# x in a load of its own, and its transposes ahead of the centring of the query weights

### What does this kernel compute?

```
x  [16, 128, 128]    ctx [16, 128, 128]    mask [16, 1, 128, 128]
q = layernorm(x) @ Wq.T + bq        v = ctx @ Wv.T + bv        k = ctx @ Wk.T + bk
scores = q . v / sqrt(8), masked;   attn = softmax(scores);    a = attn . k
x1 = x + tanh(g_xattn) * (a @ Wo.T + bo)
x2 = x1 + tanh(g_ffn) * (routed experts (2 of 8, squared relu) + shared expert)(layernorm(x1))
```

### What does the change do?

x^T moves out of the first load into a tile and a load of its own (128 KB), issued first. The second load holds the query weights and the small columns (80 KB). Masks, context and output weights follow as before. Both transposes of x wait for the first load only and stand ahead of the centring, where the second had stood behind it. Six warm-up matmuls instead of seven.

```diff
--- before.py
+++ after.py
@@ -36,7 +36,7 @@
 SCORE_SCALE = float(HEAD_DIM) ** -0.5
 MASKED = -(2.0 ** 100)
 LOWEST = -3.0e38
-WARM_UP = 7
+WARM_UP = 6
 REPEATS = P // EXPERTS
 BANK = 512
 DIAG = P + HEAD_DIM
@@ -58,14 +58,14 @@
 
 
 
-XQ_COLS, XQ_WIDTH = columns((("x_t", LOCAL * P), ("wq", P), ("bq", 1), ("bv", 2), ("bv_scale", 2), ("v_scale", 2), ("bk", 1),
+XQ_COLS, XQ_WIDTH = columns((("wq", P), ("bq", 1), ("bv", 2), ("bv_scale", 2), ("v_scale", 2), ("bk", 1),
                              ("bo", 1), ("gates", 2), ("heads", IN_GROUP), ("heads_max", IN_GROUP), ("pad", 13)))
 CV_COLS, CV_WIDTH = columns((("ctx", LOCAL * P), ("wv", P)))
 OUT_COLS, OUT_WIDTH = columns((("wk", P), ("wo_n", P), ("wo", P), ("gate", EXPERTS), ("gate_b", EXPERTS),
                                ("before", EXPERTS * EXPERTS), ("pad", 48)))
 
 
-def build(nc, xq_w, cv_w, masks, out_w, up_w, down_w, out):
+def build(nc, x_w, xq_w, cv_w, masks, out_w, up_w, down_w, out):
     ctx = ExitStack()
     with ctx:
         def sb(name, shape, dt=F32):
@@ -75,6 +75,7 @@
             return ctx.enter_context(nc.semaphore(name))
 
 
+        x_sb = sb("x_sb", [P, LOCAL * P])
         xq_sb = sb("xq_sb", [P, XQ_WIDTH])
         cv_sb = sb("cv_sb", [P, CV_WIDTH])
         out_sb = sb("out_sb", [P, OUT_WIDTH])
@@ -214,7 +215,7 @@
             return bank(j, 3, 0, P)
 
 
-        s_xq, s_cv, s_masks, s_wo, s_up_in, s_down = (sem(f"s_{n}_in") for n in ("xq", "cv", "masks", "wo", "up", "down"))
+        s_x, s_xq, s_cv, s_masks, s_wo, s_up_in, s_down = (sem(f"s_{n}_in") for n in ("x", "xq", "cv", "masks", "wo", "up", "down"))
         s_out = [sem(f"s_out{j}") for j in range(LOCAL)]
 
         (s_one, s_power, s_ident, s_ident16, s_nc, s_zero_k, s_zero_ones, s_ones, s_lowest, s_bvs, s_warm, s_table,
@@ -248,6 +249,7 @@
 
         @block.sync
         def _(sp):
+            sp.dma_start(x_sb[:, :], x_w[:, :]).then_inc(s_x, 16)
             sp.dma_start(xq_sb[:, :], xq_w[:, :]).then_inc(s_xq, 16)
             sp.dma_start(mask_in[:, :, :], masks[:, :, :]).then_inc(s_masks, 16)
             sp.dma_start(cv_sb[:, :], cv_w[:, :]).then_inc(s_cv, 16)
@@ -299,7 +301,7 @@
             pool.wait_ge(s_wo, 16)
             pool.tensor_scalar(wo_scaled[:, :], out_c("wo"), tanh_g[:, 0:1], None, ALU.mult).then_inc(s_wo_scaled, 1)
             pool.wait_ge(s_out_bias, 1)
-            pool.tensor_scalar(x_biased[:, :], xq_c("x_t"), out_bias[:, :], None, ALU.add).then_inc(s_x_biased, 1)
+            pool.tensor_scalar(x_biased[:, :], x_sb[:, :], out_bias[:, :], None, ALU.add).then_inc(s_x_biased, 1)
 
             for j in range(LOCAL):
                 pool.wait_ge(s_ve2, j + 1)
@@ -446,7 +448,7 @@
                           start=True, stop=True)
 
             def transpose_x(j):
-                pe.transpose(x_ps(j), xq_c("x_t")[:, j * P:(j + 1) * P], ident[:, :]).then_inc(s_x_ps, 1)
+                pe.transpose(x_ps(j), x_sb[:, j * P:(j + 1) * P], ident[:, :]).then_inc(s_x_ps, 1)
 
             def centre_query_weights():
                 pe.wait_ge(s_nc, 1)
@@ -457,7 +459,7 @@
 
             def project_queries(j):
                 pe.wait_ge(s_wq_c, 1)
-                pe.matmul(xw_ps(j), xq_c("x_t")[:, j * P:(j + 1) * P], wq_c[:, :], start=True, stop=True).then_inc(s_xw_ps, 1)
+                pe.matmul(xw_ps(j), x_sb[:, j * P:(j + 1) * P], wq_c[:, :], start=True, stop=True).then_inc(s_xw_ps, 1)
 
             def project_values():
                 pe.matmul(bank(1, 0, 0, LOCAL * P), cv_c("wv"), cv_c("ctx"), start=True, stop=True).then_inc(s_v_ps, 1)
@@ -604,10 +606,11 @@
             for _ in range(WARM_UP):
                 keep_busy()
             pe.wait_ge(s_ident, 1)
+            pe.wait_ge(s_x, 16)
+            transpose_x(0)
+            transpose_x(1)
             pe.wait_ge(s_xq, 16)
-            transpose_x(0)
             centre_query_weights()
-            transpose_x(1)
             query_bias()
             project_queries(0)
             project_queries(1)
@@ -953,8 +956,8 @@
     for core in range(CORES):
         mine = slice(core * LOCAL, (core + 1) * LOCAL)
         own = {
+            "x_w": x[mine].transpose(2, 0, 1).reshape(P, LOCAL * P),
             "xq_w": side_by_side(XQ_COLS, {
-                "x_t": x[mine].transpose(2, 0, 1).reshape(P, LOCAL * P),
                 "wq": np.asarray(L0_xattn_Wq).T,
                 **small,
             }),
@@ -966,7 +969,7 @@
         }
         arrays = {**own, **shared}
         in_maps.append({n: np.ascontiguousarray(arrays[n])
-                        for n in ("xq_w", "cv_w", "masks", "out_w", "up_w", "down_w")})
+                        for n in ("x_w", "xq_w", "cv_w", "masks", "out_w", "up_w", "down_w")})
     nc = bacc.Bacc("TRN2", target_bir_lowering=False, num_devices=1)
     args = [nc.dram_tensor(n, a.shape, mybir.dt.from_np(a.dtype), kind="ExternalInput").ap() for n, a in in_maps[0].items()]
     out = nc.dram_tensor("out", (P, LOCAL, P), F32, kind="ExternalOutput").ap()
```

### What does the profiler show before the change?

One profiled execution on the slowest core, in us unless ns is written; L12 is line 12 of the kernel. 1 busy time (PEld: TensorE's weight loads), 2 busy tenths in 40 slices (PEclk: granted clock), 3 DMA queues, 4 the chain that ended last, 5 costly groups with the idle time before them and its releaser, 6 DMA issues.

```text
span 34.8 us, 908 instructions; the slowest of 8 cores (34.3 to 34.8 us)
## 1 busy us (share of the span) xinstructions
PE 29.9 (86%) x343; PEld 21.8 (63%) x343; DVE 20.4 (59%) x70; ACT 15.7 (45%) x41; POOL 9.6 (27%) x30
## 2 busy tenths in 40 slices
PE   0899999999999999999999999999999908989000
PEld 0333599565758953754739976879999706967000
DVE  0740076979299679918000968541999899592400
ACT  0960233019500939099339900413969899220000
POOL 3830368985000090000000000063064416207000
PEclk9999999999999999999999999999999999999995
DMA  0087944268930000000000000000000000000220
GB/s 0 0 169 208 193 127 138 90 81 332 364 127 0 0 0 19 0 0 0 0 0 0 0 19 0 0 0 0 0 9 0 0 0 0 0 19 0 75 75 0
DMA packets 1156, 1.78 MB, mean 51 GB/s; under 512 B 128, under 2 KB 768, under 8 KB 1152
## 3 DMA queue, kind: packets, MB, share of 16 engines
q1 hardware_dynamic: 1152, 1.72, 17.6%
HBM read 1.59 MB, written 0.13 MB: 49 GB/s over the span
## 4 chain that ended last, share of the span: by engine, by line
PE 79%; ACT 7%; issue 3%; DVE 3%; DVEq 0%
PE ps L535 12%; PE ps L445 9%; PE ps L512 8%; PE ps L577 7%; PE ps L499 7%; PE ps L485 6%; PE ps L598 3%; PE ps L590 3%; PE ps L460 3%; ACT relu L395 3%; PE ps L559 2%; PE ps L505 2%; PE ps L527 2%; PE ps L565 2%; ACT q_top L354 2%
## 5 line engine op out<-in xcount | busy, mean ns | idle before, releaser
L727 DVE TENSOR_REDUCE q_sb<-ps 128x4 f32<-128x512 f32 x8 | 5.0, 684 | 1.3 <-PE ps L499 1.3
L376 ACT ACTIVATE probsT<-ps 128x512 f32<-128x512 f32 x8 | 4.1, 604 | 2.0 <-PE ps L512 2.0
L306 POOL TENSOR_TENSOR rstd<-var_eps,power 128x1 f32<-128x1 f32 x2 | 1.1, 560 | 11.5 <-DVE var_eps L749 11.5
L445 PE MATMUL ps<-warm 128*128 128x512 bf16 x7 | 3.2, 630 | 1.0 <-DVE warm L831 1.0
L732 DVE RECIPROCAL inv_den<-ps 128x128 f32<-128x128 f32 x2 | 1.9, 958 | 2.9 <-PE ps L535 2.9
L577 PE MATMUL ps<-ncT,up_sb 128*128 128x128 f32 x24 | 3.5, 282 | 0.0
L598 PE MATMUL ps<-down_sb,act_w 128*128 128x128 f32 x16 | 2.5, 290 | 1.0 <-DVE act_w L821 0.9
L577 PEld LDWEIGHTS ps<-ncT,up_sb 128*128 128x128 f32 x24 | 3.0, 193 | 0.0
L598 PEld LDWEIGHTS ps<-down_sb,act_w 128*128 128x128 f32 x16 | 2.0, 190 | 1.4 <-DVE act_w L821 1.4
L535 PE MATMUL ps<-probsT,keys 128*32 128x128 f32 x64 | 2.5, 276 | 0.0
L485 PE MATMUL ps<-mask_add,ident 128*128 128x512 bf16 x8 | 2.5, 419 | 0.0
(11 more groups left out here) (105 smaller groups left out, 62.8 us busy)
## 6 DMA issues: line engine op xcount, KB each, us to landing
up_sb<-up_w SPq DMA_DIRECT2D x1, 384.0 KB, 2.9
down_sb<-down_w SPq DMA_DIRECT2D x1, 384.0 KB, 3.8
out_sb<-out_w SPq DMA_DIRECT2D x1, 256.0 KB, 4.8
xq_sb<-xq_w SPq DMA_DIRECT2D x1, 208.0 KB, 3.0
cv_sb<-cv_w SPq DMA_DIRECT2D x1, 192.0 KB, 4.6
mask_in<-masks SPq DMA_DIRECT2D x1, 128.0 KB, 2.9
out<-x SPq DMA_DIRECT2D x2, 64.0 KB, 1.7
```

The source lines that it names most:

```text
L376: act_e.activation(probsT[:, j, g, :, :].rearrange("p i q -> p (i q)"), bank(j, g), ACT.Exp).then_inc(s_probs, 1)
L445: pe.matmul(bank(1, 3), warm[:, :], warm[:, :].unsqueeze(1).to_broadcast([P, IN_GROUP, P]), start=True, stop=True)
L727: dve.tensor_reduce(tops, bank(j, g).rearrange("p (n i k) -> p n i k", n=2, k=P), AX.X, ALU.max).then_inc(s_max, 1)
```

### How long did it take before?

| | |
|---|---|
| time, median of 2 runs | 36.81 us (36.81 to 36.81) |
| profiled execution: its own time | 37.02 us |
| profiled execution: span of its slowest core | 34.8 us |
| spans of the 8 cores | 34.3 to 34.8 us |
| TensorE matmul busy | 29.9 us (86%) |
| VectorE / ScalarE / GpSimd busy | 20.4 / 15.7 / 9.6 us |
| share of the chain that ended last: TensorE | 79% |
| the warm-up matmuls (L445, seven) in that chain | 9% |

### What was predicted before the run?

TensorE was taken to bound the kernel from warm-up to scores. Removing one warm-up matmul pulls 0.45 us forward, worth 0.22 us at half pace: 36.81 - 0.22 = 36.6 us, range 36.3 to 36.95.

### What happened to the run time?

The kernel now needs 2.7% more time.

The changed kernel is slower: 38.41 us median (37.58 to 39.08, 11 runs) against 36.79 us (36.66 to 36.98, 10 runs). The ratio is 1.027, with a 95% interval of 1.022 to 1.033. The profiled execution took 38.76 us; its slowest core, core 7, spans 36.6 us.

What follows compares the result with a forecast made beforehand.

Steps and rivals of the forecast that it cites:

- GpSimd may take some of the gain back but not add time: Masks on GpSimd: their load slips from 4.20 to about 4.65 us, which may reduce the gain but not lengthen the kernel.
- Almost no gap in front of the centring: TensorE before the centring: two transposes fill 3.76 to 4.18 us, while the query weights take the mask load's place (4.20 us).
- If the change of pace stays at its time: TensorE at half pace until about 6.9 us, inside the mask matmuls; then 0.45 us pulled forward is worth 0.22 us.
- strongest way to the slower side: Second load late, TensorE pauses before centring, half pace lasts about 1 us longer: 0.5 us cost, 37.2 us; over 2% slower 0.07.
- only queue: Warm-up matmuls run until 4.21 us, though the first load was in by 3.81 us: about 0.4 us merely queue.
- The gain of 0.22 us: Whole kernel: one warm-up matmul removed pulls work 0.45 us earlier, at half pace worth 0.45 / 2 = 0.22 us.
- The context load in time: Context and values load slips from 6.3 to about 6.75 us, still ahead of its matmul near 7.0 us.
- x earlier, projections earlier: x alone (128 KB) in before the sixth warm-up ends near 3.76 us; all after the centring 0.45 us earlier.
- The two transposes side by side: Both transposes of x, 0.21 us each, fill TensorE from 3.76 to 4.18 us ahead of the centring.

### Why was the prediction wrong?

The prediction was 36.6 us; the kernel took 38.41 us in the median, against 36.79 us before. Two causes act, and since the slowest of eight cores sets the time, they do not simply add.

The main cause of the median is that in 10 of 13 executions one to three cores keep TensorE at half pace too long, on the traced one until about 10 us. Such a core, called a late core here, spans 35.8 us or more; these executions took 38.09 to 39.08 us. The mask does not set their time: with the wait for the mask taken out of the changed kernel it still took 38.54 us, and the old kernel with its single load, the two transposes together and six warm-up matmuls took 38.45 and 38.77 us in its two executions with such a core. Leaving out warm-up matmuls brings such cores about: with five instead of seven and nothing else changed, the old kernel took 37.65 us against 36.74 us, with a core of 35.8 us or more in 3 of 4 executions, where 21 executions with seven had none. The changed kernel leaves out one of them; put back, with the load still split, it had a late core in 1 of 8 executions instead of 10 of 13.

The second cause holds the other cores, and by their rows accounts for the three other executions, 37.58 to 37.65 us: the split put one more load ahead of the mask load, and GpSimd computes the mask addend before the 1/deviation that the queries wait for. With the split alone (seven warm-up matmuls, the second transpose behind the centring again) the kernel took 37.66 us against 36.79 us. With the wait for the mask taken out of the changed kernel, the cores that are not late spanned 34.4 us on average instead of 35.0 us.

- **"GpSimd may take some of the gain back but not add time": this step failed.** The masks were taken to slip from 4.20 to 4.65 us, one issue of 0.42 us. They slipped to 4.94 to 5.56 us, since the load also took 3.2 to 3.8 us from issue instead of 2.8 to 3.1 us. On GpSimd there were only 0.27 us of idle time between the first mask and rstd on core 0, and the sum gave that row no place. A delay of 1.18 us there came out as 0.99 us at rstd and 0.99 us at the scores. Putting the mask load right, though, would not have been enough: with no wait for the mask and seven warm-up matmuls, the two executions without a late core took 37.43 and 37.52 us, no better than the 37.33 to 37.62 us with that wait, as the second load landed at up to 5.2 us.
- **"Almost no gap in front of the centring": this step failed on three cores of the traced execution.** The transposes ended at 4.21 us, as forecast. The second load landed between 3.2 and 4.8 us over the eight cores, not at 4.2 us; three cores paused for 0.24 to 0.61 us. The forecast took the landing from one core and one row.
- **"If the change of pace stays at its time", read as about 6.9 us: this step failed on the late cores.** In the kernel before, the pace doubles between 3.9 and 6.9 us on its eight cores. On core 7 of the changed kernel, after a pause of 0.33 us at half pace, it came at about 10.3 us. The other two cores with a pause were at full pace by its end and did not lose it. The prediction named this case as the strongest way to the slower side, with 1 us of half pace more, 0.5 us of cost and 37.2 us (36.6 + 0.5 is 37.1); it lasted some 3.4 us more, from the centring to the scores the traced core took 1.82 us more, and the case was common, not rare. That 0.4 us of warm-up was "only queue" was wrong: without it late cores appear.
- **The gain of 0.22 us: not seen.** With one load, both transposes ahead of the centring and six warm-up matmuls, the two executions without a late core took 36.99 and 37.09 us against 36.96 us, and with the wait for the mask taken out of the changed kernel the cores that are not late spanned 34.4 us on average, as before the change.
- **The context load in time: right.** It landed at 6.2 us, ahead of its matmul.
- **x earlier, projections earlier: right for the most part on the five cores without a pause, and worth nothing there.** They began the projections at 4.61 to 5.00 us, the three others at 5.31 to 5.71 us, where the eight cores before began at 4.75 to 5.49 us. On core 0 it was 0.61 us earlier; TensorE then waited 1.06 us for the mask and 0.56 us for the queries.
- **The two transposes side by side: no effect.** With both transposes ahead of the centring, one load and seven warm-up matmuls the kernel took 36.98 us against 36.74 us, ratio 1.006 (0.995 to 1.017).

What stays open is which pauses are harmful, and whether it is the pause or the shorter warm-up that does the harm. Six cores in the traces kept half pace beyond 8 us, and all had paused at half pace, for 0.19 to 0.78 us; yet with five warm-up matmuls two cores that paused 0.51 us ran their projections at full pace from 5.1 us. That fewer warm-up matmuls make late cores is shown; that the pause does it is argued from these six cores, and a rule for a single core was not found. Seven warm-up matmuls with the split load did not keep every core from it (3 of 12 executions), and none of these three was traced: that their second load was late is only argued. Nor were the three executions of the changed kernel without a late core traced, so how they divide between the late mask and the late second load is not shown.

### What carries over to other kernels?

A load put in front moves every later one, so follow the one behind it to the engine that uses it, and look at what stands behind that use in the engine's own program: here it was a mask addend with 0.3 us of slack in front of the 1/deviation. Read landings and idle times from all cores, not from one, since the slowest of eight sets the time. Warm-up matmuls that overrun the load are not waste as long as TensorE is at half pace: they cover part of the spread of its landing. With one load and both transposes ahead of the centring, leaving out one of 0.43 us gave 38.45 and 38.77 us in two of four executions, against at most 37.13 us with it.

### What did the runs show of the hardware?

- The point where TensorE's pace doubles differs between cores of one execution of the same program: 3.9 to 6.9 us before. The granted clock reads 1.00 through the slow stretch at the start, and 0.50 from 10 to 12 us on a core that had waited 1.22 us for the mask addend, when the mask load stood behind the context load in the old kernel. Another core of that execution waited 1.61 us and kept 1.00.
- The same 80 KB load took 1.9 to 3.5 us from issue to landing on eight cores of one execution of the changed kernel, and the 128 KB load ahead of it 2.1 to 2.3 us. The split raised the packets on the load and store queue from 1152 to 1296 at the same 1.72 MB.
- A load's place in the queue showed in its landing. The Trainium skill, page "DMA: Bandwidth & Descriptors", section "Queues, rings and completion order", says that each DMA engine takes the descriptors of one queue in order. The mask load agrees: its first use came at 4.1 to 4.4 us as second load, at 4.9 to 5.6 us as third, and at 5.4 to 6.6 us behind the 192 KB context load.
